# Where the high part of the softmax weights of two score chunks is made: ScalarE's exponential or VectorE's cast

### What is the reference?

```python
def _L1_attn_ref(x, w_qkv, w_out, b_out):
    ...
    scores = jnp.einsum('bhid,bhjd->bhij', q, k) * d ** (-0.5)
    A = jax.nn.softmax(scores, axis=-1)
    z = jnp.einsum('bhij,bhjd->bhid', A, v)
    z = z.transpose(0, 2, 1, 3).reshape(B, N, h * d)
    return z @ w_out + b_out
```

### Which lines change?

ScalarE makes the high part of all three jobs by an exponential ahead of the f32 one; VectorE's cast and its semaphore are gone. GpSimd's subtraction no longer waits for the cast, and the transpose of the high part waits for three high exponentials per tile, where it waited for two and the cast.

```diff
-                sp.wait_ge(cast_in, n + 1)
-                sp.wait_ge(exp_hi, (NJ - 1) * (n + 1))
+                sp.wait_ge(exp_hi, NJ * (n + 1))
                 sp.dma_start_transpose(pT_hi[:, F % 2, :, at], p_hi[:, n % PH, :]).then_inc(pT_hi_in[i], 16)
...
-                    if e:
-                        nc.scalar.activation(to_hi, src, ACT.Exp, scale=head(T),
-                                             bias=mneg[:, n % 2:n % 2 + 1]).then_inc(exp_hi, 1)
+                    nc.scalar.activation(to_hi, src, ACT.Exp, scale=head(T),
+                                         bias=mneg[:, n % 2:n % 2 + 1]).then_inc(exp_hi, 1)
                     nc.scalar.activation(to_32, src, ACT.Exp, scale=head(T),
                                          bias=mneg[:, n % 2:n % 2 + 1]).then_inc(exp_in, 1)
...
-            def cast_p(n):
-
-                k = NJ * n
-                v.wait_ge(exp_in, k + 1)
-                if n >= PH:
-                    v.wait_ge(pT_hi_in[n % TC], 16 * (n // TC))
-                    v.wait_ge(lo_in, NJ * (n - PH + 1))
-                nc.vector.tensor_copy(p_hi[:, n % PH, BANK:3 * BANK], p32[:, k % PX, :]).then_inc(cast_in, 1)
...
-                if 0 < n <= NU:
-                    cast_p(n - 1)
...
-                    if e == 0:
-                        pool.wait_ge(cast_in, n + 1)
                     pool.wait_ge(exp_in, k + 1)
```

More of the change, by code:

```diff
@@ L1464, in rows_attention_phase @@
     exp_in = m.sem("exp_ready1")
-    cast_in = m.sem("p_hi_cast1")
     lo_in = m.sem("p_lo_ready1")
```

### What does the profiler show before the change?

The page is one execution under the profiler, slowest core; times in us unless marked ns, Lnnn a source line. Parts: engine busy times, 40 slices in busy tenths (PEclk is TensorE's granted clock), DMA queues, the critical chain, the costliest instruction groups (busy, mean ns, idle before and its releaser), DMA issues. The chain is left out here.

```text
span 2825.1 us, 46617 instructions
## 1 busy us (share of the span) xinstructions
PE 2601.6 (92%) x14668; PEld 1393.1 (49%) x14668; DVE 2397.6 (85%) x4580; ACT 2096.6 (74%) x3973; POOL 2317.3 (82%) x1804
## 2 busy tenths in 40 slices
PE   4787777779999999999999999799999999999999
PEld 2222222345555555555555555455555555555554
DVE  7999999978989999999999998578877777777766
ACT  7454554459999999999999999566666666666656
POOL 2798999949999999999999999567777777777757
PEclk8899999989999999999999999899999999999999
DMA  4666666435555555555555554499999999999970
GB/s 150 176 174 180 158 158 164 126 96 135 132 127 135 132 126 135 133 129 132 135 134 132 127 135 102 83 167 174 184 189 188 188 188 185 189 186 188 188 139 34
DMA packets 745656, 419.13 MB, mean 148 GB/s; under 512 B 690113, under 2 KB 701377, under 8 KB 744258
## 3 DMA queue, kind: packets, MB, share of 16 engines
q1 hardware_dynamic: 745410, 416.15, 68.6%
HBM read 239.12 MB, written 5.90 MB: 87 GB/s over the span
## 5 line engine op out<-in xcount | busy, mean ns | idle before, releaser
L1407 POOL TENSOR_TENSOR p_lo<-p,p_hi 128x768 f16<-128x768 f32 x432 | 711.5, 1647 | 95.6 <-ACT p L1224 95.3
L1723 ACT ACTIVATE p_rows<-s_ps,max_neg,escale 128x1024 f32<-128x1024 f32 (+2 forms) x432 | 429.6, 994 | 310.0 <-DVE max_neg L1745 310.0
L1905 POOL TENSOR_TENSOR u<-p_rows,xt 128x1024 f16<-128x1024 f32 (+2 forms) x288 | 465.2, 1644 | 143.4 <-DVE xt L1770 142.7
L1223 ACT ACTIVATE p_hi<-s_ps,escale 128x384 f16<-128x384 f32 x864 | 513.6, 594 | 64.0 <-PE s_ps L1005 52.4
L1735 DVE TENSOR_REDUCE max_parts<-s_ps 128x1 f32<-128x512 f32 (+1 forms) x720 | 431.1, 634 | 142.3 <-PE s_ps L1606 138.3
L1295 DVE TENSOR_REDUCE max_parts<-max_ps 128x1 f32<-128x384 f32 x864 | 468.3, 547 | 95.0 <-PE max_ps L1019 77.6
L1224 ACT ACTIVATE p<-s_ps,escale 128x384 f32<-128x384 f32 x864 | 513.4, 594 | 0.0
L1389 POOL TENSOR_TENSOR ch<-h,xt 128x384 f32<-128x384 f32 x384 | 384.8, 1002 | 2.8 <-issue 2.7
L711 POOL TENSOR_TENSOR ch<-h,c_sb 128x512 f32<-128x512 f32 (+1 forms) x320 | 362.8, 1166 | 5.6 <-DMA dx_rows<-rows_dram 3.2
L1250 DVE TENSOR_TENSOR_SCAN h<-da,state,dbx 128x384 f32<-128x384 f32 x320 | 321.2, 1004 | 5.8 <-ACT da L1132 3.8
L1905 POOL TENSOR_TENSOR ur<-p_rows,xt 128x1024 f16<-128x1024 f32 x144 | 232.6, 1644 | 92.2 <-DVE xt L1770 92.2
(11 more groups left out here) (297 smaller groups left out, 5360.5 us busy)
## 6 DMA issues: line engine op xcount, KB each, us to landing
rows<-rows_dram SPq DMA_DIRECT2D x384, 384.0 KB, 5.1
dx_rows<-rows_dram SPq DMA_DIRECT2D x256, 256.0 KB, 4.2
dx_rows<-rows_dram SPq DMA_DIRECT2D x64, 128.0 KB, 2.9
pick<-in_pick SPq DMA_DIRECT2D x4, 1024.0 KB
xin<-in_xin SPq DMA_DIRECT2D x2, 1152.0 KB, 6.5
xres<-in_xin SPq DMA_DIRECT2D x2, 1152.0 KB, 7.8
pT_hi<-xt SPq DMA_TRANSPOSE x144, 4.7
out<-out_sb SPq DMA_DIRECT2D x8, 256.0 KB, 2.0
```

The costliest lines, as they stand in the source:

```text
L1223: nc.scalar.activation(p_hi[:, n % PR, j, :], src, ACT.Exp, scale=sc).then_inc(exp_hi, 1)
L1407: nc.gpsimd.tensor_tensor(p_lo[:, n % PR], p32[:, n % PR], p_hi[:, n % PR], ALU.subtract).then_inc(lo_in, 1)
L1723: nc.scalar.activation(to_32, src, ACT.Exp, scale=head(T), bias=mneg[:, n % 2:n % 2 + 1]).then_inc(exp_in, 1)
L1905: nc.gpsimd.tensor_tensor(p_lo[n % PH][:, lo:hi], p32[:, k % PX, 0:hi - lo], p_hi[:, n % PH, lo:hi], ALU.subtract).then_inc(lo_in, 1)
```

### How fast was the old version?

| what | before |
|---|---|
| time, median of 3 runs | 2830.93 us (2827.32 to 2835.28) |
| the profiled execution's own time | 2826.87 us |
| its span in the profile | 2825.1 us |
| TensorE matmuls (PE) busy | 2601.6 us, 92% |
| VectorE (DVE) busy | 2397.6 us, 85% |
| ScalarE (ACT) busy | 2096.6 us, 74% |
| GpSimd (POOL) busy | 2317.3 us, 82% |
| VectorE cast of the change (line 1770) | 144 times, median 685 ns, first at 1808.2 us, last at 2725.8 us |

### What happened to the run time?

Slower: a run takes 1.2% more time than it did.

| what | before | after |
|---|---|---|
| time, median of 4 runs of each | 2829.12 us (2827.09 to 2835.28) | 2866.61 us (2862.47 to 2867.61) |
| ratio | | 1.0125, 95% interval 1.011 to 1.014 |
| span of the profiled execution | 2825.1 us | 2864.6 us |
| ScalarE busy, whole span | 2096.6 us | 2255.3 us |
| VectorE busy, whole span | 2397.6 us | 2302.5 us |

The kernel became 37.5 us (1.25%) slower. The last three lines are taken from the starts of each tile's first exponential in the two timelines, and put 34 us of the two profiles' difference of 39.5 us into image 1's attention, all of it from tile 32 on. Another 3.8 us lie ahead of it, where both kernels run the same code; runs of the kernel before differ among themselves by more.

The account below looks back on a forecast made before the run. TensorE was taken to bind the steady stretch before; the ScalarE loop, lengthened to 6.50 us, would then bind two of three tiles. 32 us there plus 7 us earlier make 39 us: 2870 us predicted, between 2852 and 2884.

Parts of the forecast that it names:

- The loop: Score banks, maximum, exponentials, banks again: from 5.39 to 6.50 us per tile, raising two of three steady tiles to 6.50 us.
- The price of one exponential: The second 1024-column exponential on ScalarE costs what the existing one takes from its start to the next start, 1.11 us.
- GpSimd starts about when it did: GpSimd's subtractions keep about their start, since their data come from the delayed f32 exponential; no size given.
- The third tile of each turn "stays" at 6.74 us: In the steady turn of three, the third tile keeps about 6.74 us; the three together lose 0.82 us.
- The first 27 tiles at plus 7 us: Tiles before 1990 us: more TensorE work each, but the first five lack weighted sums and pay up to 1.11 us each.
- The sum: Whole kernel: 32 us from the 39 groups of three from 1990 us on, plus 7 us before, 39 us slower.
- The strongest way to end otherwise: Freed cast time shortens scores to maximum; loop under 6.3 us, about 2828 us; faster 4%, within 0.3% 8%.

### Why was the prediction right, and which of its terms were not?

A tile's period is the time from its first exponential to the next tile's. In the last 111 of the 144 tiles, the steady ones, the periods repeat in turns of three: 6.33, 5.84 and 6.70 us before, 6.48, 6.48 and 6.87 us after.

**The loop: right.** The prediction said that the added exponential stands at the head of a loop (score banks are freed by the f32 exponentials, refilled with scores, whose maximum starts the next exponentials), that this loop takes 5.39 us and would take 6.50 us, and that it would then bind two of three tiles. It measured 6.48 us, and those tiles went from 6.33 and 5.84 to 6.48 us each. The longer loop is the main cause of the measured 37.5 us: 34.8 us of it appear in the steady tiles, whose time went from 701.27 to 736.08 us. With the exponential added and the cast kept, the steady tiles took 736.96 us, as after the change; with an exponential of the same size put behind the last one that frees a bank instead, the whole kernel took 2831.89 us, as before (2831.9 in the runs beside it).

**The price of one exponential: right.** 1.11 us from start to start was taken from the existing one; the first leg of the loop, from the first exponential to the refill of the banks, grew by 1.09 us (3.03 to 4.12). The Trainium skill, "ScalarE: Activation LUTs", section "What ACT_TABLE_LOAD costs", gives 186 ns, 0.833 ns per column and 93 ns per pointer operand, less 93 ns of overlap: an estimate of 1.13 us for 1024 columns with two pointers. The trace's 1.11 us agrees within 2%.

**GpSimd starts about when it did: right.** In the steady stretch its first subtraction starts 2.44 us after the tile's first exponential, where it was 2.36 us before; the added exponential takes the place of the cast in that chain.

**The third tile of each turn "stays" at 6.74 us: wrong.** It went from 6.70 to 6.87 us. In a tile after the change whose refill of chunks 3 and 4 is late, those two chunks end at about 2535.06 us (the third matmul of chunk 4 starts at 2534.95 and the next would follow 0.11 us later), but the next tile's chunk 0 starts at 2535.41, since its bank waits for the third f32 exponential, which ends at 2535.35 (2534.56 + 0.79). These 0.35 us then lie in the next period, which TensorE's own work binds: 6.51 + 0.35 = 6.86 us, with 6.51 us being that tile's period where the low parts came early enough (in the kernel with the cast left out and nothing added). Before, the same tile had 0.19 us above 6.51; that they were a wait for transposed low parts is argued from the run with the cast left out, where GpSimd starts 1.0 us earlier and they are gone. The three changes, 0.15 + 0.64 + 0.17 us, make 0.96 us per three tiles where 0.82 was predicted; the 37 groups of the steady tiles give 35.5 us, and 34.8 us were measured.

**The first 27 tiles at plus 7 us: wrong.** By the starts of the exponentials they came out 2.5 us shorter. The added exponential does cost there (the second to fourth periods grew by 1.09, 0.85 and 2.09 us), but two things gave it back, and neither was in the sum. With the exponential added and the cast kept, these tiles took 8.8 us more than before.

First, in the fifth tile, before, TensorE waited 2.22 us for a transposed low part, and its granted clock then fell, as this row and this window of the kernel before show:

```profile
1832.15 0.32 PE L1642 MATMUL pv_ps<-pT_hi,tok_hi 128*128 128x384 f16 x1 [2.22 <-DMA pT_lo<-ur]
```

```profile
1835.00:1841.00 6.00, 6.00 (x24) 3.19 (x25) 1.97 (x4) 0.00 (x0) 4.06 (x3) 0.64 0.88 166
```

A mean of 0.64 means that part of it ran at 1.2 GHz instead of 2.4. These are two windows of the kernel after:

```profile
1829.00:1839.00 10.00, 7.58 (x37) 3.90 (x37) 5.57 (x13) 6.78 (x9) 6.80 (x5) 0.83 0.97 182
1839.00:1845.00 6.00, 5.72 (x34) 2.93 (x34) 3.68 (x9) 4.93 (x6) 4.77 (x3) 1.00 0.76 144
```

The mean was 0.83 from 1829 to 1839 us, but 1.00 from 1839 to 1845, where most of the fifth tile now lies, and the fourth and fifth periods took 14.04 us together instead of 17.87; with the exponential added and the cast kept they took 14.20.

Second, VectorE's steps for the router (small operations on its logits). These are the rows before, with GpSimd's subtractions beside VectorE's cast and two small operations:

```profile
1951.03 0.69 DVE L1770 CAST xt<-p_rows 128x1024 f16<-128x1024 f32 x1 [0.68 <-ACT p_rows L1723]
...
1951.86 4.97 POOL L1905 TENSOR_TENSOR u<-p_rows,xt 128x1024 f16<-128x1024 f32 x3 [1.20 <-DVE xt L1770]
1951.97 2.19 DVE L758 TENSOR_TENSOR router_exp<-lg,top 128x144 f32<-128x144 f32 x1
...
1954.08 1.74 DVE L743 TENSOR_TENSOR cand<-lg,top 128x144 f32<-128x144 f32 x1
```

and these the same after:

```profile
1949.38 4.84 POOL L1889 TENSOR_TENSOR ur<-p_rows,xt 128x1024 f16<-128x1024 f32 x3 [2.63 <-ACT p_rows L1720]
...
1954.22 0.31 DVE L758 TENSOR_TENSOR router_exp<-lg,top 128x144 f32<-128x144 f32 x1
...
1954.44 0.30 DVE L743 TENSOR_TENSOR cand<-lg,top 128x144 f32<-128x144 f32 x1
```

Before, the cast released GpSimd just as VectorE came to its two-input operations, and each lasted about as long as the GpSimd operation beside it: 2.19 and 1.74 us instead of 0.31 and 0.30, beside subtractions of 2.13 and 1.64 us on average. After, they start as GpSimd has ended (1949.38 + 4.84 = 1954.22). The Trainium skill, "SBUF — State Buffer", section "Who interferes with whom", says that a VectorE instruction with two SBUF inputs contends with a GpSimd instruction that reads SBUF; the trace agrees, with 2.19 us beside GpSimd and 0.31 us without. With the exponential added and the cast kept the first operation took 2.18 us again, and the eight periods around these steps 62.5 us, against 53.0 after the change and 54.7 before; with the cast left out and nothing added it took 0.31 us, and the periods 52.8 us.

**The sum: right in part by luck.** The tiles behind the first 27 took 36.4 us more where 32 were predicted, the first 27 took 2.5 us less where 7 more were predicted; the two errors have opposite signs. 39 us were predicted in all, 34 are found in the two timelines of this attention, and 37.5 by the medians of the runs; the two profiles put another 3.8 us ahead of it, where both kernels run the same code.

**The strongest way to end otherwise,** that the freed cast time shortens the path from scores to maximum, did not come: from the refill of the banks to the next exponential it is 2.36 us, in the bare loop before and in the steady stretch after. Leaving out the cast alone gave 6.5 us (2831.9 to 2825.45), and where they lie is shown only in part: in the two profiles its steady tiles are 7.5 us shorter, all of it in the third tile of each turn (6.51 us for 6.70 by the medians), while its first 32 tiles are 6 us longer, for the reason told below.

### What carries over to other kernels?

An engine with a third of its time idle can still stand in a loop with less slack than one instruction: look for a stage in which the bounding engine has little else to do, read the bare period of the loop there, and compare it, with the added time, with the period of the full stage, tile by tile where tiles take turns. Work that must move to such an engine goes behind the last instruction that frees a buffer, if its result can wait that long; an exponential whose result nothing used cost nothing there. After a change in timing, count also which operations of VectorE now run beside GpSimd's, and which no longer do.

### What was not expected of the hardware?

What VectorE loses beside GpSimd hung on which of the two started first. With the cast left out and nothing added, three small VectorE operations of one tensor input each came 0.18 us behind a GpSimd start and took the whole of GpSimd's three subtractions, 4.74 us:

```profile
1866.02 4.84 POOL L1905 TENSOR_TENSOR ur<-p_rows,xt 128x1024 f16<-128x1024 f32 x3 [2.66 <-ACT p_rows L1723]
1866.20 4.74 DVE L1803 TENSOR_SCALAR xres<-t,ln_mv,rstd 128x127 f32<-128x127 f32 x3
```

After the change the same three operations end 0.06 us before GpSimd's start (1866.56 + 0.85 us against 1867.47), and take 0.85 us, as in the kernel before. With the cast left out, the next score maximum waited behind them, and such a tile's period was 8.87 us instead of 6.33; the next one's was shorter, 5.38 instead of 6.17 us. Five such tiles, with the two behind each, took 108.8 us where they took 100.8 before: more than the 6 us by which the first 32 tiles grew.
